# Causal attention: the pair-exchanged copy of keys and queries by DMA instead of by a second projection

### What does this kernel compute?

```python
def _rope(q, k):
    ...
    emb = jnp.concatenate([freqs, freqs], axis=-1)
    cos = jnp.cos(emb)[None, None]
    sin = jnp.sin(emb)[None, None]
    def rotate(x):
        x1 = x[..., ::2]
        x2 = x[..., 1::2]
        return jnp.stack([-x2, x1], axis=-1).reshape(x.shape)
    return (q * cos + rotate(q) * sin, k * cos + rotate(k) * sin)

q = (x @ wq.T + bq).reshape(Bx, Sx, H, DK).transpose(0, 2, 1, 3)
k = (x @ wk.T + bk).reshape(Bx, Sx, H, DK).transpose(0, 2, 1, 3)
v = (x @ wv.T + bv).reshape(Bx, Sx, H, DV).transpose(0, 2, 1, 3)
q, k = _rope(q, k)
scores = jnp.einsum('bhqd,bhkd->bhqk', q, k)
causal = jnp.triu(jnp.ones((Sx, Sx), dtype=bool), k=1)
scores = jnp.where(causal[None, None], -jnp.inf, scores)
attn = jax.nn.softmax(scores / math.sqrt(DK), axis=-1)
out = jnp.einsum('bhqk,bhkd->bhqd', attn, v)
return out.transpose(0, 2, 1, 3).reshape(Bx, Sx, H * DV) @ wo.T + bo
```

### What was edited?

The projections KB and QB go, and with them their weight columns. ScalarE copies the projection with its bias from PSUM into `raw`; two DMAs, one for the odd rows and one for the even, write it row-exchanged into `swapped`; VectorE multiplies `swapped` by the sine in SBUF and adds it to the cosine product, which now stays in its PSUM bank. `raw` and `swapped` are single buffers, so the next copy waits for the last exchange, and the next exchange for the last sum. The later phases are put off by fixed numbers of score groups: the sine and sum by 2, the rounding by 3, the remainder by 4; the DMA queue's program gets the same kind of list, and the costs in `arranged` are changed.

```diff
-    part = sb("part", [P, QB])
+    raw = sb("raw", [P, QB])
+    swapped = sb("swapped", [P, QB])
...
-    HEAVY = ("KA", "KB", "QA", "QB", "V")
-    PE_COST = {"KA": 1.0, "KB": 1.0, "QA": 1.0, "QB": 1.0, "V": 1.2, "M": 0.4, "X": 0.27, "D": 1.0, "O": 1.2}
-    DVE_COST = {"KA": 0.8, "KB": 1.5, "QA": 0.8, "QB": 1.5, "V": 0.8, "M": 0.0, "X": 0.7, "D": 0.0, "O": 0.8}
-    HELD = {"KB": 4.5, "QB": 4.5, "M": 0.8, "D": 4.5}
+    HEAVY = ("K", "Q", "V")
+    PE_COST = {"K": 1.0, "Q": 1.0, "V": 1.2, "M": 0.4, "X": 0.27, "D": 1.0, "O": 1.2}
+    DVE_COST = {"K": 3.0, "Q": 3.0, "V": 0.8, "M": 0.0, "X": 0.7, "D": 0.0, "O": 0.8}
+    HELD = {"K": 6.5, "Q": 6.5, "M": 0.8, "D": 4.5}
+    TURN_AFTER, ROUND_AFTER, REST_AFTER = 2, 3, 4
...
-        if what[0] in ("KB", "QB") and piece[0] in ("KB", "QB"):
-            return True
-        return what[0] == "X" and what[2] == 0 and piece in (("KB", what[1]), ("QB", what[1]))
+        return what[0] == "X" and what[2] == 0 and piece in (("K", what[1]), ("Q", what[1]))
...
+        def swap(n):
+            sp.wait_ge(raw_ready, n)
+            if n > 1:
+                sp.wait_ge(joined, n - 1)
+            sp.dma_start(swapped[0:P:2, :], raw[1:P:2, :]).then_inc(swap_done, 16)
+            sp.dma_start(swapped[1:P:2, :], raw[0:P:2, :]).then_inc(swap_done, 16)
...
-            if kind == "KB":
-                move_keys(t)
-            elif kind == "QB":
-                move_queries(t)
+            if kind in ("K", "Q"):
+                swap(2 * t + 1 + (kind == "Q"))
+                pending += [(scored + ROUND_AFTER, "top", piece), (scored + REST_AFTER, "rest", piece)]
+                pending.sort(key=lambda entry: entry[0])
...
+        def copy_raw(piece, n):
+            out, _ = wait_side(piece)
+            if n > 1:
+                act.wait_ge(swap_done, 32 * (n - 1))
+            at = CA_B + (piece[0] == "Q")
+            act.activation(raw[:, :], out, ACT.Identity,
+                           bias=head_w[:, piece[1] // BLOCKS % 2, at:at + 1]).then_inc(raw_ready, 1)
...
+            elif what[0] in ("K", "Q"):
+                copy_raw(what, 2 * what[1] + 1 + (what[0] == "Q"))
+                pending.append((scored + ROUND_AFTER, what))
...
-        def times_cosine(piece, at):
-            t = piece[1]
-            out, free = wait_side(piece)
-            dve.scalar_tensor_tensor(part[:, :], out, bias(t, at), columns(t, 0), ALU.add, ALU.mult).then_inc(free, 1)
-
-        def add_sine(piece, cosine, at, n):
+        def times_cosine(piece, at, n):
             t = piece[1]
             out, _ = wait_side(piece)
-            dve.scalar_tensor_tensor(out, out, bias(t, at), columns(t, 1), ALU.add, ALU.mult).then_inc(swung, 1)
+            dve.wait_ge(raw_ready, n)
+            dve.scalar_tensor_tensor(out, out, bias(t, at), columns(t, 0), ALU.add, ALU.mult).then_inc(cosined, 1)
+
+        def add_sine(piece, n):
+            out = side[:, bank_of(piece)[0], :]
+            dve.wait_ge(swap_done, 32 * n)
+            dve.tensor_tensor(swapped[:, :], swapped[:, :], columns(piece[1], 1), ALU.mult).then_inc(swung, 1)
+            dve.wait_ge(cosined, n)
             dve.wait_ge(swung, n)
-            bank, k = bank_of(cosine)
-            dve.wait_ge(side_free[bank], k + 1)
-            dve.tensor_tensor(out, out, part[:, :], ALU.add).then_inc(joined, 1)
-            dve.wait_ge(joined, n)
+            dve.tensor_tensor(out, out, swapped[:, :], ALU.add).then_inc(joined, 1)
...
-    causal = np.concatenate([wk, wk[:, :, swap], wq, wq[:, :, swap], wv, bk, bk[:, swap], bq, bq[:, swap], bv], axis=2)
+    causal = np.concatenate([wk, wq, wv, bk, bq, bv], axis=2)
```

More of the change, by code:

```diff
@@ L36 @@
 FP4_MIDDLES = (0.25, 0.75, 1.25, 1.75, 2.5, 3.5, 5.0)
-CA_K, CA_Q, CA_V, CA_B, CA_BV = 0, 2 * P, 4 * P, 5 * P, 5 * P + 4
-CW = 6 * P + 4
+CA_K, CA_Q, CA_V, CA_B, CA_BV = 0, P, 2 * P, 3 * P, 3 * P + 2
+CW = 4 * P + 2
 LOG_EXP_SET = "natural_log_exp_and_others"
@@ L953, in causal_attention @@
     found_free = sem("found_free")
+    raw_ready = sem("raw_ready")
+    swap_done = sem("swap_done")
+    cosined = sem("cosined")
     swung = sem("swung")
@@ L1026, in put @@
             (finds if kind == "X" else banks).append(until)
-            if kind == "QB":
+            if kind == "Q":
                 moved[piece[1]] = until + 3.0
@@ L1081, in needed @@
         if atom == "S":
-            return where(what)[3] == 0 and piece[1] <= step_of[what] and piece[0] in ("KB", "QB", "M")
+            return where(what)[3] == 0 and piece[1] <= step_of[what] and piece[0] in ("K", "Q", "M")
         if next_in_bank(piece) == what or what[0] == "O" and piece == ("D", what[1]):
             return True
-        if what[0] in ("KB", "QB") and piece[0] in ("KB", "QB"):
-            return True
-        return what[0] == "X" and what[2] == 0 and piece in (("KB", what[1]), ("QB", what[1]))
+        return what[0] == "X" and what[2] == 0 and piece in (("K", what[1]), ("Q", what[1]))
     program = arranged()
@@ L1118, in half, with move_keys_top @@
             return slice(h * DH, (h + 1) * DH)
-        def move_keys(t):
+        def swap(n):
[4 more added lines that the diff above has]
+            sp.dma_start(swapped[1:P:2, :], raw[0:P:2, :]).then_inc(swap_done, 16)
+        def move_keys_top(t):
             p, j = divmod(t, BLOCKS)
@@ L1127, in move_keys, with move_keys_rest @@
                                  top[half(h), :].bitcast(F32)).then_inc(top_moved[0], 16)
-            wait_used(("KB", t))
+        def move_keys_rest(t):
+            p, j = divmod(t, BLOCKS)
+            cols = slice(j * QB, (j + 1) * QB)
+            wait_used(("K", t))
             for h in range(2):
@@ L1131, in move_keys, with move_queries_top @@
                              rest[half(h), :].bitcast(F32)).then_inc(rest_moved[0], 16)
-        def move_queries(t):
+        def move_queries_top(t):
             sp.wait_ge(rounded, 2 * t + 2)
@@ L1138, in move_queries, with move_queries_rest @@
                                  top[half(h), :].bitcast(F32)).then_inc(top_moved[1], 16)
-            wait_used(("QB", t))
+        def move_queries_rest(t):
+            wait_used(("Q", t))
             for h in range(2):
@@ L1152, in _ @@
         sp.dma_start(rotary[:, :, :], rotary_in).then_inc(loaded, 16)
-        sp.dma_start(part[:, 0:2 * P], masks_in).then_inc(loaded, 16)
+        sp.dma_start(raw[:, 0:2 * P], masks_in).then_inc(loaded, 16)
         load_w(1)
@@ L1157, in _, with later @@
         sp.wait_ge(primed, 1)
-        for atom, piece in program:
+        def later(phase, piece):
+            kind, t = piece[0:2]
+            if phase == "load":
+                wait_used(("V", t))
+                wait_used(("Q", t))
+                load_w(t // BLOCKS + 2)
+            elif phase == "top" and kind == "K":
+                move_keys_top(t)
+            elif phase == "top":
+                move_queries_top(t)
+            elif kind == "K":
+                move_keys_rest(t)
+            else:
+                move_queries_rest(t)
+        pending, scored = [], 0
+        for atom, piece in program:
+            while any(needed(atom, piece, waiting) for _, _, waiting in pending):
+                later(*pending.pop(0)[1:])
+            if atom == "S":
+                scored += 1
+                while pending and pending[0][0] <= scored:
+                    later(*pending.pop(0)[1:])
             if atom != "P":
@@ L1161, in _ @@
             kind, t = piece[0:2]
-            if kind == "KB":
-                move_keys(t)
-            elif kind == "QB":
-                move_queries(t)
+            if kind in ("K", "Q"):
+                swap(2 * t + 1 + (kind == "Q"))
+                pending += [(scored + ROUND_AFTER, "top", piece), (scored + REST_AFTER, "rest", piece)]
+                pending.sort(key=lambda entry: entry[0])
             elif kind == "V" and t % BLOCKS == BLOCKS - 1 and t // BLOCKS + 2 < PAIRS:
-                wait_used(("V", t))
-                wait_used(("QB", t))
-                load_w(t // BLOCKS + 2)
+                pending.append((scored + REST_AFTER + 1, "load", piece))
             elif kind == "M":
@@ L1174, in _ @@
                 load_o(t // BLOCKS + 2)
+        for _, phase, piece in pending:
+            later(phase, piece)
     @block.tensor
@@ L1251, in run_piece @@
             kind, t = piece[0:2]
-            if kind == "KA":
+            if kind == "K":
                 if t % BLOCKS == 0:
@@ L1255, in run_piece @@
                 project(piece, CA_K)
-            elif kind == "KB":
-                project(piece, CA_K + P)
-            elif kind == "QA":
+            elif kind == "Q":
                 project(piece, CA_Q)
-            elif kind == "QB":
-                project(piece, CA_Q + P)
             elif kind == "V":
@@ L1333, in weigh @@
                                scale=SCALE).then_inc(weighed, 1)
+        def copy_raw(piece, n):
[5 more added lines that the diff above has]
```

(68 more changed lines are left out.)

### What does the profiler show before the change?

How to read it: one execution, slowest core, us unless ns; L and a number is a source line. 1 busy time by engine, 2 the same in 40 slices (tenths; PEclk the granted TensorE clock), 3 DMA queues, 4 the chain that set the end, 5 groups by cost and what they waited for, 6 DMA issues and landing times. The chain is left out here.

```text
span 3026.6 us, 29066 instructions
## 1 busy us (share of the span) xinstructions
PE 2553.2 (84%) x10104; PEld 1216.3 (40%) x10104; DVE 1877.7 (62%) x2629; ACT 1907.3 (63%) x1295; POOL 1798.7 (59%) x824
## 2 busy tenths in 40 slices
PE   4889999999999999998962454889989899989997
PEld 2434334343343343433321242445445444444443
DVE  4767767777677776775745873546655555545552
ACT  0799999999999999999991221223333333333333
POOL 0377777777777777777773213245646454545654
PEclk8899999999999999999985566889999999999998
DMA  4112121221212212121100003222121221212200
GB/s 126 43 47 71 39 78 34 48 73 38 75 35 54 67 37 75 34 57 39 22 0 7 0 0 84 68 53 48 43 59 37 55 58 42 49 42 46 50 22 19
DMA packets 86215, 141.94 MB, mean 47 GB/s; under 512 B 15094, under 2 KB 21174, under 8 KB 85942
## 3 DMA queue, kind: packets, MB, share of 16 engines
q1 hardware_dynamic: 86070, 140.09, 19.3%
HBM read 37.14 MB, written 26.74 MB: 21 GB/s over the span
## 5 line engine op out<-in xcount | busy, mean ns | idle before, releaser
L480 POOL TENSOR_TENSOR da_sums<-da_sums,da_weights 128x1024 f32<-128x1024 f32 x448 | 1069.1, 2386 | 171.3 <-ACT da_weights L455 134.4
L558 DVE TENSOR_SCALAR da_weights<-da_scores 128x1024 f32<-128x1024 f32 x512 | 625.0, 1221 | 371.8 <-PE da_scores L401 370.0
L1332 ACT ACTIVATE ca_weights<-ca_scores 128x512 f32<-128x512 f32 (+3 forms) x640 | 310.0, 532 | 682.6 <-PE ca_scores L1287 402.6
L1437 POOL TENSOR_TENSOR ca_sums<-ca_sums,ca_weights 128x1024 f32<-128x1024 f32 (+3 forms) x264 | 520.0, 1970 | 340.8 <-ACT ca_weights L1332 335.6
L416 PE MATMUL da_mixed<-da_weights,da_values 128*64 128x512 f32 x2048 | 593.8, 662 | 143.9 <-ACT da_weights L455 143.9
L400 PE MATMUL da_scores<-da_q_high,da_k_both 128*128 128x512 f32 x1024 | 518.2, 506 | 9.4 <-DMA da_q_low<-da_aux 5.7
L445 ACT ACTIVATE da_weights<-da_weights 128x4096 f32<-128x4096 f32 x128 | 456.4, 3614 | 100.8 <-DVE da_weights L558 100.5
L1487 DVE TENSOR_REDUCE ca_maxima<-ca_found 128x1 f32<-128x512 f32 (+3 forms) x640 | 368.7, 606 | 190.0 <-PE ca_found L1216 123.7
L453 ACT ACTIVATE da_weights<-da_weights,da_eps 128x4096 f32<-128x4096 f32 (+1 forms) x96 | 464.8, 4842 | 0.4
L455 ACT ACTIVATE da_weights<-da_weights 128x4096 f32<-128x4096 f32 (+1 forms) x96 | 456.9, 4760 | 9.1 <-ACT da_weights L453 0.4
L401 PE MATMUL da_scores<-da_q_low,da_k_both 128*128 128x512 f32 x1024 | 417.6, 408 | 0.0
(11 more groups left out here) (167 smaller groups left out, 2612.1 us busy)
## 6 DMA issues: line engine op xcount, KB each, us to landing
k_store<-da_top SPq DMA_DIRECT2D x128, 128.0 KB
da_k_both<-k_store SPq DMA_DIRECT2D x32, 512.0 KB
da_q_high<-da_top SPq DMA_DIRECT2D x128, 128.0 KB
ca_k_both<-ca_top SPq DMA_DIRECT2D x128, 128.0 KB, 2.4
ca_q_high<-ca_top SPq DMA_DIRECT2D x128, 128.0 KB, 2.3
k_store<-da_rest SPq DMA_DIRECT2D x64, 128.0 KB
da_q_low<-da_rest SPq DMA_DIRECT2D x64, 128.0 KB
ca_k_both<-ca_rest SPq DMA_DIRECT2D x64, 128.0 KB, 2.3
```

What stands on the lines that cost most here:

```text
L480: pool.tensor_tensor(total, total, weights[:, u % RING, :], ALU.add).then_inc(summed, 1)
L558: dve.tensor_scalar(weights[:, g % RING, :], scores[:, g % 2, :], -2.0, 0.0, ALU.mult, ALU.max).then_inc(clipped, 1)
L1437: pool.tensor_tensor(total, total, new, ALU.add).then_inc(summed, 1)
```

### How fast was the old version?

| | |
|---|---|
| time before | 3024.84 us, median of 3 (3024.22 to 3028.76) |
| the profiled execution | 3028.45 us, span 3026.6 us |
| causal attention in it | from about 1829 us to about 2995 us |
| busy over the span | PE 84%, ACT 63%, DVE 62%, POOL 59% |
| granted TensorE clock over the span | 0.909 of full speed |

### Did it help?

Change in run time: +1.7%.

The changed kernel takes 3078.40 us (median of 4 runs, 3073.69 to 3080.95) against 3024.53 us of the kernel before (4 runs): ratio 1.0173, 95% interval 1.0156 to 1.0191, slower by about 52 us. The profiled execution has a span of 3079.1 us.

What follows compares the result with a forecast made beforehand. TensorE was taken to set the pace: 3025 us less 61 for projections, plus 8 for fills and 7 for exchange waits, is 2979, less some bank waits 2975 us; 8 times in 10 between 2950 and 3005.

Steps and rivals of the forecast that it cites:

- the right engine: In the middle of causal attention TensorE sets the pace, busy 93.9 us of 100 at a granted clock of 0.99.
- 64 projections at 0.95 us are 61 us of the engine that sets the pace: Removing 64 of 128 projections of 512 columns saves TensorE 0.95 us each after overlap, 61 us in all.
- The smaller gain that the prediction hoped for: Some of TensorE's 15 us of waiting for the remainder before projections may go: six pieces, not eight, pass three banks per step.
- ScalarE copies 38 us on an engine that is a third busy: 64 added ScalarE copies of 0.60 us, 38 us on an engine a third busy; nothing added for them in the sum.
- 5 to 10 us for VectorE's waits on the exchange: In the steady part VectorE sometimes waits for an exchange ahead of searches TensorE needs: 5 to 10 us, 7 in the sum.
- 8 us for the two fills: In the two starting fills, copy and exchange lengthen the keys' chain by 3 to 4 us each, 8 us together.
- The strongest way to the other side: VectorE and ScalarE stand about 1.2 us per exchange in 64 turns, TensorE stops behind: 3035 us; slower by over 0.2%: 0.06.

### Why was the prediction wrong?

The prediction forecast 2975 us, 50 us less, and the kernel took 3078 us, 52 us more. It named the right engine and sized the removed work about right, and had the wrong sign. By the chain of experiments, each kernel one edit from the next, at 3022 us:

| step | ratio after it | its cost |
|---|---|---|
| kernel before | 1.0000 | |
| 64 second projections out (cosine product kept in its bank) | 0.9896 | -31 us |
| 64 ScalarE copies in | 1.0034 | +42 us |
| deferrals of 2, 3 and 4 score groups | 0.9971 | -19 us |
| the new model costs, thus the new order | 1.0074 | +31 us |
| sine product with both operands in SBUF | 1.0088 | +4 us |
| the exchange: its DMAs and the waits for them | 1.0173 | +26 us |

The main cause of the measured 52 us is that the new way to the neighbour's rows is a chain through ScalarE and the DMA queue that VectorE, the next in the fixed order, stands for: the copies cost 42 us and the exchange 26 us, 68 together, more than twice the 31 us that the removed projections gave. The new order adds 31 us, and the deferrals give 19 back. The rows are costs in this sequence; the order's was 15 us instead of 31 when it was tried with the exchange on, and each is uncertain by about 7 us. In the traces the same is seen as time in which TensorE runs no matmul, its gaps: 77.8 us more of them between before and after, and an estimated 29 us for matmuls at half clock, against some 54 us of matmul work less (an estimate too: what remains of the 52.6 us by which this part of the program grew).

**"64 projections at 0.95 us are 61 us of the engine that sets the pace."** This is the first term that failed. The work was sized about right: with the projections left out of the kernel before, the time outside TensorE's gaps fell from 1048.2 to 990.5 us, 57.7 us. But its gaps grew from 128.8 to 148.3 us, and the kernel was 31 us faster by the ratio (38 us in the two traces). The projections had filled time in which TensorE would have waited. The searches before, with the projections left out, and then with the copies put in:

```profile
L1216 PE MATMUL ca_found<-ca_k_both,ca_q_high 128*128 128x512 f32 (+3 forms) x640 | 269.5, 476 | 17.9 <-DMA ca_q_high<-ca_top 15.8 <-DVE ca_maxima L1487 1.3
L1257 PE MATMUL ca_found<-ca_k_both,ca_q_high 128*128 128x512 f32 (+3 forms) x640 | 259.9, 457 | 52.3 <-DVE ca_maxima L1536 30.5 <-DMA ca_q_high<-ca_top 19.1
L1257 PE MATMUL ca_found<-ca_k_both,ca_q_high 128*128 128x512 f32 (+3 forms) x640 | 262.3, 460 | 69.2 <-DVE ca_maxima L1538 46.7 <-DMA ca_q_high<-ca_top 20.0
```

The searches' wait for VectorE goes from 1.3 to 30.5 us. VectorE takes 0.69 us for each 128x512 result where the record of its matmul takes 0.50 us and overlaps the next, and two banks are all that lies between. A busy share of 94% did not tell that about half of this work was filling. The smaller gain that the prediction hoped for, fewer waits of TensorE for a remainder to free a bank, was there with the projections alone left out (24.3 us fell to 8.7) and turned round in the changed kernel (38.3 us).

**"ScalarE copies 38 us on an engine that is a third busy", at no price.** This is the step that was furthest off. The copies took 44.0 us of ScalarE (688 ns each) and cost 42 us of time, shown by two kernels that differ only in them and in VectorE's wait for them, 1.0034 against 0.9896. By the traces what counts is not whether ScalarE has room but who waits behind it; no run keeps the copies and drops the wait. The cosine product overwrites the bank that the copy reads, so it starts after it; VectorE's idle time before the cosine products went from 104.8 to 144.1 us, its searches stand behind, and TensorE's behind those. At one cosine product VectorE stood 1.45 us without the copy and 2.24 with it, and TensorE's next search 1.38 us without and 2.17 with: 0.79 us more for both. Over all searches the wait for VectorE went from 30.5 to 46.7 us; the gaps grew by 24.5 us in all, and the rest by 16.8, of which the clock is nearly all: 35.0 us more of it ran at half clock.

**"5 to 10 us for VectorE's waits on the exchange, 8 us for the two fills."** The fills, the preparation of the first blocks before any scores, were sized well: the scores of step 1 (counted from 0) begin 10.9 us later, at 1906.69 instead of 1895.83 us. The first fill in the timeline of the changed kernel:

```profile
1839.58 0.53 SPq L1127 DMA_DIRECT2D ca_swapped<-ca_raw  x1
...
1842.26 0.69 ACT L1374 ACTIVATE ca_raw<-ca_side,ca_head_w 128x512 f32<-128x512 f32 x1 [2.79 <-DMA ca_swapped<-ca_raw]
...
1845.91 0.47 SPq L1127 DMA_DIRECT2D ca_swapped<-ca_raw  x1
...
1848.49 0.69 DVE L1509 TENSOR_TENSOR ca_swapped<-ca_swapped,ca_rotary 128x512 f32<-128x512 f32 x1 [2.68 <-DMA ca_swapped<-ca_raw]
...
1851.93 2.38 SPq L1151 DMA_DIRECT2D ca_q_high<-ca_top  x4
1854.36 1.24 SPq L1144 DMA_DIRECT2D ca_k_both<-ca_rest  x2
1857.35 0.48 PE L1254 MATMUL ca_found<-ca_k_both,ca_q_high 128*128 128x128 f32 x1 [15.84 <-DMA ca_k_both<-ca_rest]
```

The exchange of the keys takes from 1839.58 to about 1842.2 us, and the copy of the queries waits for it, since there is one buffer (2.79 us); the exchange of the queries waits for the sum of the keys and leaves at 1845.91; VectorE waits 2.68 us for it. Then the remainder of the keys, ready since 1850.6, leaves at 1854.36, behind the queries' `q_high` moves, because the deferrals sort it so. The first search starts at 1857.35 instead of 1850.45. The steady part was sized too low: with its DMAs and the waits for them left out the kernel was 26 us faster, where 13 to 18 were allowed for fills and steady part with the copy's share of the fills in them. The line that shows a steady case:

```profile
2096.25 0.69 ACT L1374 ACTIVATE ca_raw<-ca_side,ca_head_w 128x512 f32<-128x512 f32 x1 [0.45 <-PE ca_side L1229]
...
2098.01 1.82 POOL L1484 TENSOR_TENSOR ca_sums<-ca_sums,ca_weights 128x768 f32<-128x768 f32 x1 [1.50 <-ACT ca_weights L1366]
2098.18 2.21 DVE L1509 TENSOR_TENSOR ca_swapped<-ca_swapped,ca_rotary 128x512 f32<-128x512 f32 x1
...
2101.26 0.47 SPq L1127 DMA_DIRECT2D ca_swapped<-ca_raw  x1
...
2103.89 0.69 DVE L1509 TENSOR_TENSOR ca_swapped<-ca_swapped,ca_rotary 128x512 f32<-128x512 f32 x1 [2.24 <-DMA ca_swapped<-ca_raw]
```

The copy is there at 2096.94, but the exchange leaves at 2101.26, after the sum of the block before, because both use the same `swapped` buffer, and VectorE then stands 2.24 us (idle time from the end of its search work to 2103.89). With two such buffers that waiting fell from 60.2 to 33.1 us; the time moved by less than can be measured (ratio 1.0168 against 1.0173).

**GpSimd, which the prediction did not name.** In the same lines the sine product takes 2.21 us. GpSimd's addition began just before it, at 2098.01, and ends at 2099.83, 0.56 us before the product. In the trace 29 of the 64 products are longer than 0.70 us; each of them began during an addition and ends 0.55 us after it, and together they are 31.6 us longer than at the median of 0.69. With one operand in PSUM the longest is 693 ns, though 28 of the 64 began during an addition there as well. Both operands in SBUF cost only 4 to 6 us of time (ratios 0.0014 and 0.0021 apart, with the exchange out and with it on), which is within the uncertainty of 0.002. The Trainium skill, page "SBUF — State Buffer", section "Who interferes with whom", says this beforehand: a VectorE instruction with two SBUF inputs contends with a GpSimd instruction that reads SBUF, and the one that comes second waits for all of the first. The traces agree, for the instruction that waits is the one that began second.

**The order, which the prediction took for a detail of the diff.** The model was given a VectorE cost of 3.0 and a holding time of 6.5 for K and Q, and lays the work otherwise: 22 and 13 searches stand in one row ahead of the scores of steps 2 and 3, where the kernel before had 15 and at most 2, and the spreading of the maxima for steps 7, 11, 15 and 19 stands at most one score group ahead of the scores that need it, where it stood 5 or 6 ahead. With the exchange and the second SBUF operand out, putting back the old order alone was worth 31 us (3041.09 and 3012.15 us, on two chips; ratio 1.0074 to 0.9971). The wait of the scores for the maxima, 29.1 us, went to 11.5, and 47.7 us less of the matmul time ran at half clock. In the changed kernel it looks so:

```profile
2472.75 0.38 PE L1265 MATMUL ca_side<-minus_identity,ca_highest 128*8 128x128 f32 x2 [1.26 <-DVE ca_rest L1518]
...
2474.17 0.65 PE L1336 MATMUL ca_mixed<-ca_weights,ca_values 128*64 128x256 f32 x4
...
2476.30 0.60 ACT L1384 ACTIVATE ca_top<-ca_side 128x512 fp32r<-128x512 f32 x1 [1.93 <-DMA ca_q_high<-ca_top]
2476.79 0.25 ACT L1398 ACTIVATE ca_aux<-ca_side 8x128 fp32r<-8x128 f32 x1
2477.07 1.32 SPq L1164 DMA_DIRECT2D ca_q_low<-ca_aux  x2
...
2479.49 0.80 PE L1319 MATMUL ca_scores<-ca_q_high,ca_k_both 128*128 128x512 f32 x1 [4.66 <-DMA ca_q_low<-ca_aux]
```

The maxima are spread at 2472.75 us, but ScalarE, which must copy them, stands first for the DMA of `q_high` (it rounds a block at 2476.30), so they leave at 2477.07, and the scores of step 15 (counted from 0) begin at 2479.49, after a gap of 4.66 us.

**The clock, through which a gap costs more than its length.** The stretches round that gap (length, busy PE, PEld, DVE, ACT and POOL, granted clock, DMA share, GB/s):

```profile
2470.00:2479.50 9.50, 3.58 (x28) 2.05 (x26) 3.91 (x7) 2.96 (x8) 2.65 (x3) 0.80 0.46 113
2479.50:2490.00 10.50, 10.50 (x33) 5.37 (x33) 3.57 (x5) 4.65 (x8) 2.37 (x1) 0.70 0.41 101
2490.00:2500.00 10.00, 9.80 (x49) 5.24 (x50) 5.78 (x11) 3.75 (x7) 7.89 (x4) 1.00 0.36 80
```

In the 9.5 us that hold its gaps TensorE is busy for 3.58 us, and in the 10.5 us after the long gap, with no idle time at all, the granted clock averages 0.70. By the trace's clock intervals it falls to 0.5, 1.2 GHz, at 2475.63 us, inside the long gap, and is back at 1.00, 2.4 GHz, at 2485.87 us. That the clock gate answers to idle time is also what the Trainium skill says, page "TensorE: Matmul & The Clock Gate", section "What's actually happening"; the trace agrees. Over the part of the program the time at half clock grows from 129.1 to 236.4 us, and the matmul time in it from 89.6 to 147.7 us; less work alone did not do it, for with only the projections left out it was 72.1 us. This is why the time outside the gaps fell by only 25.2 us where taking the projections out alone had taken 57.7.

The strongest way to the other side that the prediction gave, VectorE and ScalarE standing in their fixed order until the 61 us are given back, is the nearest to what happened, at 3078 us where it said 3035; slower was held for 6% likely. It had only the exchange in it (26 us), not the copies (42 us), the order or the 30 us that the projections did not give.

### What carries over to other kernels?

When work moves from the busiest engine to a less busy one, ask who is next in line behind the new step: here 44 us of copies on an engine a third busy cost 42 us, because VectorE's order is fixed and its searches feed TensorE. Price the removal of filling work at less than its busy time where that engine waits for a slower partner over two banks (58 us of work were worth 31), and count with each new gap the half clock that comes with it (here 78 us of gaps and an estimated 29 us of clock). And treat the cost numbers of a scheduling model as part of the change: changed alone they moved this kernel by 31 us without the exchange and by 15 with it.

### What did the runs show of the hardware?

- A VectorE product of 128x512 with both operands in SBUF takes 0.68 to 0.69 us alone and up to 2.89 us when it begins during a GpSimd addition; it then ends 0.55 us after the addition does. With one operand in PSUM it takes at most 0.69 us in all 64 cases, 28 of which began during an addition.
- A DMA of 64 rows of 2 KB that skips every other partition, SBUF to SBUF, takes 0.46 to 0.61 us to issue (three of 128 took 0.68 to 1.47) and lands 2.0 us (median; 1.9 to 4.3) after its issue began, no slower than the plain moves beside it (2.3 us).
- Copying 128x512 with a bias from PSUM (Identity) took ScalarE 0.69 us, the plain Copy of the same size 0.60 us.
